# A four-block graph network kernel: one-pass leaky slopes, transposed head columns, stacks through device memory, and LayerNorm scaling on ScalarE

### Which function is being tuned?

```python
# block 0: one-head graph attention, slope 0.2
Wh = x @ W; e = Wh @ a_src [:, :, None] + Wh @ a_dst [:, None, :]
x = layernorm(x + softmax(mask(leaky_relu(e, 0.2))) @ Wh)
# block 1: eight-head attention, head size 32, masked by adj
x = layernorm(x + softmax(mask(q @ k.T / sqrt(32))) @ v @ Wo.T + bo)
# block 2: four-head graph attention (slope 0.01, elu), a second one over the
# four heads' 1024 features, elu, feed-forward, inner layernorm with gamma, beta
h = elu(gat4(x)); o = elu(gat1(h)); y = relu(o @ w1 + b1) @ w2 + b2 + o
x = layernorm(x + layernorm(y) * gamma + beta)
# block 3: message passing
x = layernorm(x + deg * (x @ Wi.T + b) + adj @ (x @ Wj.T))
```

### Which lines change?

- Edge scores: the leaky slope, before a scaled copy on ScalarE and a maximum on VectorE, is one Prelu on ScalarE; the row maximum is negated in the reduction.
- The two columns of source and target scores are kept in the widened `wh` and `wh3` tiles and split with them, instead of in tiles and by operations of their own.
- The four heads' source and target scores of block 2 are made transposed in one 128-row tile `eT` (high parts in its first half, low in its second), and `g2a` adds them by selector matrices: six matmuls instead of eleven.
- The q and k stacks go out to device memory (four stores of 256 KB a pair) and come back (six loads of 256 KB), instead of 24 copies of 64 KB inside SBUF.
- The scaling of four of the five LayerNorms moves from VectorE to ScalarE; GpSimd makes its offset with two more small operations.
- The tiles are laid out anew, and the issue order of all engines is another.

```diff
+        spilled = nc.dram_tensor("spilled", [NG, 2, 2, P, C * G * P], F32, kind="Internal").ap()
...
+            def spill(name):
+                def fn(g):
+                    src = g.qq if name == "q" else g.kk
+                    for k, half in enumerate(("_hi", "_lo")):
+                        sp.wait_ge(S[name + half], g.all)
+                        sp.dma_start(spilled[g.i, "qk".index(name), k], f(src[k][:]).rearrange("p c n -> p (c n)")) \
+                          .then_inc(S[spilling(g, name)], 16)
+                return fn
...
             def stack(name, order):
                 def fn(g):
-                    src, to = (g.qq, g.qs) if name == "q" else (g.kk, g.ks)
-                    sp.wait_ge(S[name + "_hi"], g.all)
-                    sp.wait_ge(S[name + "_lo"], g.all)
+                    to = g.qs if name == "q" else g.ks
+                    sp.wait_ge(S[spilling(g, name)], 64 if name == "q" else 32)
...
                     for j, which in enumerate(order):
-                        for r in range(R):
-                            sp.dma_start(f(to[DH * j:DH * (j + 1), r]), f(src[which][DH * r:DH * (r + 1)])) \
-                              .then_inc(S[f"stack{g.i}"], 16)
+                        sp.dma_start(f(to[DH * j:DH * (j + 1)]).rearrange("p r c n -> p r (c n)"),
+                                     spilled[g.i, "qk".index(name), which].rearrange("(r p) f -> p r f", r=R)) \
+                          .then_inc(S[f"stack{g.i}"], 16)
...
# GpSimd, inverse root of a LayerNorm
-                pool.wait_ge(S[n + "_rs"], g(1, 2))
+                if k == 2:
+                    pool.wait_ge(S[n + "_rs"], g(1, 2))
+                    nc.gpsimd.tensor_tensor(rs, ve, pow_t[:], ALU.pow).then_inc(S[n + "_rs"], 1)
+                    return
+                nc.gpsimd.tensor_tensor(g.off[:, k], g.mv[:, k, :, 0], minus_t[:], ALU.mult).then_inc(S[n + "_rs"], 1)
+                pool.wait_ge(S[n + "_rs"], g(1, 4))
                 nc.gpsimd.tensor_tensor(rs, ve, pow_t[:], ALU.pow).then_inc(S[n + "_rs"], 1)
+                pool.wait_ge(S[n + "_rs"], g(3, 4))
+                nc.gpsimd.tensor_tensor(g.off[:, k], g.off[:, k], rs, ALU.mult).then_inc(S[n + "_rs"], 1)
...
# ScalarE
-                high(n + "_m", g.nth(n + "a" + b), m, z, n.replace("g", "z") + "_ps", scale=slope)
+                high(n + "_m", g.nth(n + "a" + b), m, z, n.replace("g", "z") + "_ps", ACT.Prelu, alpha=slope)
...
+            def normed(k, name, rows_of):
+                def fn(g):
+                    act.wait_ge(S[f"n{k}_rs"], g(4, 4))
+                    rows_ = rows_of(g)
+                    for b in range(G):
+                        last = nc.scalar.activation(rows_[:, b], rows_[:, b], ACT.Identity, scale=g.rs[:, k, b:b + 1], bias=g.off[:, k, b:b + 1])
+                    last.then_inc(S[name], 1)
+                return fn
...
+            def er(g):
+                high("er_hi", g.all, g.eT[:], g.bank(1, slice(0, G * P)), "er_ps")
...
# VectorE
-            def leaky(g, n, z, m, small, b=""):
+            def top_of(g, n, m, small, b=""):
                 dve.wait_ge(S[n + "_m"], g.nth(n + "b" + b))
-                V.tensor_tensor(m, m, z, ALU.max).then_inc(S[n + "_l"], 1)
-                dve.wait_ge(S[n + "_l"], g.nth(n + "b" + b, 2, 1))
-                V.tensor_reduce(small(0), m, AX, ALU.max).then_inc(S[n + "_l"], 1)
-                dve.wait_ge(S[n + "_l"], g.nth(n + "b" + b, 2, 2))
-                V.tensor_scalar(small(1), small(0), -1.0, None, ALU.mult).then_inc(S[n + "_top"], 1)
+                V.tensor_reduce(small(1), m, AX, ALU.max, negate=True).then_inc(S[n + "_top"], 1)
...
             def er(g):
-                dve.wait_ge(S["er_ps"], g.all)
-                e = g.bank(1, slice(0, G * 2 * H2)).rearrange("p (g e) -> p g e", g=G)
-                V.tensor_copy(g.e2[0], e).then_inc(S["ec2"], 1)
-                dve.wait_ge(S["ec2"], g.all)
-                V.tensor_tensor(g.e2[1], e, f(g.e2[0]), ALU.subtract).then_inc(S["ed2"], 1)
+                low_half = g.eT[P // 2:P]
+                low("er_lo", g.all, low_half, g.bank(1, slice(0, G * P))[P // 2:P], low_half, "er_hi")
...
             def wh_(b):
                 def fn(g):
-                    edge_columns(g, "wh", "0", g.e0, g.wh, b)
+                    low("wh_lo", g.nth(f"wh_{b}"), g.wh[1][:, b], g.bank(b, slice(0, D + 2)), g.wh[0][:, b], "wh_hi")
...
# TensorE: er
-                for b in range(G):
-                    last = natural(g, 1, b * 2 * H2, 2 * H2, g.bT, b, WA)
-                last.then_inc(S["er_ps"], 1)
+                transposed(g, 1, 0, WA, g.bT).then_inc(S["er_ps"], 1)
# TensorE: g2a
-                    pe.wait_ge(S["ed2"], g.all)
-                    edges(g, b, part(g.e2, ALL, b, slice(0, H2)), part(g.e2, ALL, b, slice(H2, 2 * H2)), mask2_r[:]).then_inc(S["z2_ps"], 1)
+                    pe.wait_ge(S["er_lo"], g.all)
+                    if g.first:
+                        pe.wait_ge(S["cols_ready"], 1)
+                    T_.matmul(g.bank(b), ident_b[:], mask2_r[:].rearrange("p h n -> p (h n)"), start=True, stop=False)
+                    T_.matmul(g.bank(b), g.eT[:, node(b)], src_cols[:].rearrange("p h n -> p (h n)"), start=False, stop=False)
+                    for h in range(H2):
+                        last = T_.matmul(g.bank(b, slice(h * P, (h + 1) * P)), pick_dst[:, h:h + 1].to_broadcast([P, P]),
+                                         g.eT[:, node(b)], start=False, stop=h == H2 - 1)
+                    last.then_inc(S["z2_ps"], 1)
```

More of the change, by code:

```diff
@@ L27 @@
 SLOPE0, SLOPE2 = 0.2, 0.01
-STACK = 16 * 2 * 3 * R
+STACK = 16 * 2 * 3
 SCALE = 1.0 / float(np.sqrt(DH))
@@ L54 @@
     "SP": """
-        stq.0 stk.0 stq.1 stk.1 stq.2 stk.2 stq.3 stk.3 out.0 out.1 out.2 out.3""",
+        stq.0 ldq.0 stk.0 ldk.0 stq.1 ldq.1 stk.1 ldk.1 stq.2 ldq.2 stk.2 stq.3 ldk.2 ldq.3 stk.3 ldk.3 out.0 out.1 out.2 out.3""",
     "POOL": """
-        x0.0 Wq.0 x0.1 Wk.0 Wv.0 x0.2 Wo.0 n0.0 xr.0 Wh.0 n0.1 x0.3 Wout.0 n0.2 xr.1 xr.2 w1.0 w2.0 W3.0 n0.3 xr.3 n1.0 x2.0
-        xb.0 n1.1 x2.1 xb.1 n1.2 g2c0.0 g2c1.0 g2c0.1 x2.2 xb.2 g2c1.1 n1.3 g2c0.2 hh0.0 g2c1.2 hh1.0 hh2.0 hh0.1 hh3.0 g2c0.3
@@ L87 @@
-    "PE": """
[L88 to L97, removed]
+        Wq.0 x0.0 wh_0.0 x0.1 Wk.0 wh_1.0 g0b.0 g0c.0 wh_0.1 Wv.0 wh_1.1 pt0.0 x0.2 Wo.0 Wh.0 wh_0.2 g0b.1 wh_1.2 g0c.1 n0b.0
@@ new lines @@
+        pt0.1 x0.3 g0b.2 x1T.0 g0c.2 q.0 Wout.0 pt0.2 wh_0.3 k.0 n0b.1 wh_1.3 x1T.1 g0b.3 v.0 q.1 g0c.3 pt0.3 v.1 w1.0 w2.0
+        n0b.2 k.1 x1T.2 e0.0 W3.0 p0.0 q.2 n0b.3 k.2 x1T.3 e1.0 e0.1 p1.0 q.3 p0.1 v.2 e1.1 e2.0 k.3 e2.1 p1.1 p2.0 e0.2 v.3
+        e3.0 e1.2 p0.2 p3.0 e3.1 p2.1 e0.3 p1.2 p0.3 oT.0 e1.3 p3.1 p1.3 n1b.0 e2.2 x2.0 x2T.0 oT.1 p2.2 er.0 e2.3 e3.2 p2.3
+        e3.3 g2b0.0 p3.2 n1b.1 g2b1.0 x2.1 x2T.1 p3.3 g2c0.0 er.1 g2c1.0 oT.2 g2b0.1 oT.3 g2d0.0 g2d1.0 g2c0.1 g2b1.1 gx0.0
@@ new lines @@
+        g2c1.1 n1b.2 gx1.0 g2d0.1 x2T.2 g2d1.1 hT0.0 hT1.0 hh0.0 gx0.1 n1b.3 hT2.0 er.2 hh1.0 gx1.1 hh2.0 hT3.0 x2T.3 x2.2
+        hT0.1 hh3.0 g2b0.2 hh0.1 hT1.1 g2b1.2 er.3 g2c0.2 hT2.1 hh1.1 g2c1.2 wh3_0.0 hT3.1 g2d0.2 hh2.1 wh3_1.0 hh3.1 g2b0.3
+        g2c0.3 g2d1.2 g3b.0 wh3_0.1 g2b1.3 g3c.0 gx0.2 g2c1.3 pt3.0 wh3_1.1 x2.3 gx1.2 g3b.1 g2d0.3 av3.0 g2d1.3 g3c.1 hT0.2
+        hT1.2 hh0.2 gx0.3 pt3.1 hT2.2 hh1.2 o3T.0 gx1.3 av3.1 hT3.2 hh2.2 hh3.2 f1.0 hT0.3 f1h.0 hh0.3 hT1.3 o3T.1 hh1.3 hT2.3
@@ new lines @@
+        wh3_0.2 hT3.3 hh2.3 hh3.3 wh3_1.2 g3b.2 g3c.2 wh3_0.3 pt3.2 f1.1 av3.2 f1h.1 wh3_1.3 o3T.2 g3b.3 n3b.0 g3c.3 f1.2 pt3.3
+        f1h.2 av3.3 x3T.0 o3T.3 mm0.0 n3b.1 f1.3 f1h.3 mm1.0 x3T.1 mm0.1 n3b.2 x3T.2 mm1.1 n3b.3 mm0.2 x3T.3 mm1.2 mm0.3 mm1.3
+        n4b.0 n4b.1 n4b.2 n4b.3""",
+    "DVE": """
+        masks.0 W0.0 wh_0.0 wh_1.0 g0b.0 g0c.0 wh_0.1 wh_1.1 pt0.0 av0.0 n0.0 wh_0.2 g0b.1 wh_1.2 Pa0.0 g0c.1 Pa1.0 pt0.1 g0b.2
+        x1T.0 g0c.2 av0.1 n0.1 q.0 pt0.2 wh_0.3 Pa2.0 k.0 wh_1.3 x1T.1 av0.2 g0b.3 n0.2 v.0 q.1 g0c.3 Pa3.0 s0.0 pt0.3 v.1 k.1
+        av0.3 x1T.2 n0.3 Po0.0 s1.0 e0.0 p0.0 q.2 k.2 x1T.3 o0.0 s0.1 e1.0 s2.0 Po1.0 e0.1 p1.0 q.3 p0.1 s1.1 Po2.0 v.2 o1.0
+        e1.1 o0.1 Po3.0 s2.1 k.3 s0.2 e2.0 e2.1 p1.1 p2.0 s3.0 s1.2 e0.2 o1.1 v.3 o2.0 s3.1 e3.0 e1.2 p0.2 p3.0 s0.3 e3.1 o3.0
+        e0.3 p2.1 p1.2 o0.2 s1.3 oT.0 p0.3 p3.1 o2.1 e1.3 o1.2 wo.0 n1.0 o0.3 s2.2 p1.3 o3.1 b3.0 s3.2 o1.3 e2.2 x2T.0 oT.1
+        s2.3 p2.2 er.0 e2.3 s3.3 wo.1 n1.1 e3.2 o2.2 p2.3 g2b0.0 p3.2 e3.3 o2.3 g2b1.0 x2T.1 p3.3 o3.2 g2c0.0 er.1 o3.3 g2c1.0
+        oT.2 g2b0.1 oT.3 g2d0.0 g2d1.0 wo.2 n1.2 g2c0.1 g2b1.1 gx0.0 wo.3 g2c1.1 gx1.0 g2d0.1 x2T.2 g2d1.1 n1.3 hT0.0 hT1.0
+        gx0.1 hT2.0 er.2 gx1.1 hT3.0 x2T.3 hT0.1 g2b0.2 hT1.1 g2b1.2 g2c0.2 hT2.1 er.3 g2c1.2 wh3_0.0 g2d0.2 hT3.1 wh3_1.0
+        g2b0.3 g2c0.3 g2d1.2 g3b.0 wh3_0.1 g2b1.3 g3c.0 gx0.2 g2c1.3 wh3_1.1 pt3.0 gx1.2 g3b.1 g2d0.3 av3.0 g2d1.3 hT0.2 hT1.2
```

(61 more changed lines are left out.)

103 lines of the change are left out of this document (35 added, 68 removed).

### What did one profiled run look like?

How to read it: one execution, slowest core, us unless ns; L and a number is a source line. 1 busy time by engine, 2 the same in 40 slices (tenths; PEclk the granted TensorE clock), 3 DMA queues, 4 the chain that set the end, 5 groups by cost and what they waited for, 6 DMA issues and landing times. The chain is left out here.

```text
span 270.4 us, 4549 instructions; the slowest of 8 cores (263.3 to 270.4 us)
## 1 busy us (share of the span) xinstructions
PE 211.2 (78%) x1536; PEld 196.8 (73%) x1536; DVE 202.0 (75%) x587; ACT 150.5 (56%) x442; POOL 103.3 (38%) x109
## 2 busy tenths in 40 slices
PE   0018684764978599999999999999999997867660
PEld 0018584754978599899998999999999996755440
DVE  0585689899979556778877975856564489999995
ACT  1114747215765563793697698988777637431210
POOL 1081597107800000042354244538235535643532
PEclk9999799597999869999999999999999999999996
DMA  6999703234333443000000000000000000000004
GB/s 147 277 347 305 245 2 99 68 87 104 95 99 88 106 106 88 4 0 4 0 0 2 2 2 0 2 1 2 0 0 2 1 2 0 0 2 1 0 0 155
DMA packets 9255, 16.55 MB, mean 61 GB/s; under 512 B 2064, under 2 KB 4368, under 8 KB 8720
## 3 DMA queue, kind: packets, MB, share of 16 engines
q1 hardware_dynamic: 9232, 16.26, 21.0%
HBM read 8.92 MB, written 1.05 MB: 37 GB/s over the span
## 5 line engine op out<-in xcount | busy, mean ns | idle before, releaser
L399 POOL TENSOR_TENSOR n_ve<-n_mv,eps_t 128x2 f32<-128x2 f32 x20 | 4.3, 217 | 85.1 <-DVE n_mv L797 85.1
L437 POOL TENSOR_TENSOR hT_lo<-he,hT_hi 128x512 fp32r<-128x512 f32 x16 | 20.6, 1290 | 20.7 <-ACT hT_hi L610 20.6
L551 ACT ACTIVATE sm<-ps,s1neg 128x128 f32<-128x128 f32 x64 | 22.6, 372 | 10.0 <-DVE s1neg L862 10.0
L266 PE MATMUL ps<-w_lo,xT_hi 128*128 128x258 f32 x16 | 6.6, 414 | 19.8 <-DVEq L726 19.4
L945 DVE SCALAR_TENSOR_TENSOR he<-he,ps 128x512 f32<-128x512 f32 x16 | 10.9, 683 | 11.2 <-ACT he L484 11.1
L266 PEld LDWEIGHTS ps<-w_lo,xT_hi 128*128 128x128 f32 x16 | 4.5, 283 | 20.0 <-issue 19.4
L266 PE MATMUL ps<-val_lo,pT_hi 128*128 128x128 f32 x64 | 17.7, 277 | 1.0 <-DVE pT_lo L765 0.9
L266 PE MATMUL ps<-w_lo,hT_hi 128*128 128x258 f32 x64 | 18.4, 287 | 0.2 <-POOL hT_lo L437 0.2
L484 ACT ACTIVATE wh_hi<-ps 128x256 fp32r<-128x256 f32 (+1 forms) x20 | 8.5, 424 | 17.6 <-PE ps L268 12.6
L266 PE MATMUL ps<-hT_lo,w_hi 128*128 128x256 f32 x64 | 18.3, 285 | 0.0
L268 PE MATMUL ps<-hT_hi,w_hi 128*128 128x256 f32 x64 | 18.1, 283 | 0.0
(11 more groups left out here) (235 smaller groups left out, 913.9 us busy)
## 6 DMA issues: line engine op xcount, KB each, us to landing
qs<-xT_hi SPq DMA_DIRECT2D x32, 64.0 KB, 2.0
ks<-kk_hi SPq DMA_DIRECT2D x32, 64.0 KB, 2.0
xt<-in_x_t SPq DMA_DIRECT2D x4, 256.0 KB, 11.1
xn<-in_x_n SPq DMA_DIRECT2D x4, 256.0 KB, 12.7
raw_Wqkvo<-in_weights SPq DMA_DIRECT2D x1, 1024.0 KB, 8.1
att_h<-in_att_rows SPq DMA_DIRECT2D x2, 512.0 KB, 11.3
raw_Wh<-in_weights SPq DMA_DIRECT2D x1, 1024.0 KB, 14.5
raw_Wout<-in_weights SPq DMA_DIRECT2D x1, 1024.0 KB, 18.2
```

What stands on the lines that cost most here:

```text
L266: nc.tensor.matmul(dst, a[0], b[1], start=start, stop=False)
L399: nc.gpsimd.tensor_tensor(ve, var, eps_t[:], ALU.add).then_inc(S[n + "_rs"], 1)
L437: nc.gpsimd.tensor_tensor(g.hT[1][:, h], g.he[:, h % 2].rearrange("p (c n) -> p c n", c=C), f(g.hT[0][:, h]), ALU.subtract).then_inc(S["h_ ...
L551: last = nc.scalar.activation(g.sm[:, r], g.bank(u % 2, slice(r * P, (r + 1) * P)), ACT.Exp, bias=g.s1neg[:, u % 2, r:r + 1], scale=SCALE, ...
```

### How long did it take before?

| what | value |
|---|---|
| median of three runs | 278.14 us |
| the profiled execution's own time | 272.19 us |
| its span, slowest core | 270.4 us |
| spans of the eight cores | 263.3 to 270.4 us |
| TensorE matmul / weight load busy | 211.2 (78%) / 196.8 us (73%) |
| VectorE busy | 202.0 us (75%) |
| ScalarE busy | 150.5 us (56%) |
| GpSimd busy | 103.3 us (38%) |
| mean granted TensorE clock | 0.954 |

### What was predicted before the run?

The prediction took SyncE's queue of stack copies, then TensorE, then VectorE to bound the kernel. Savings of 8 us (stacks), 7 (TensorE), 5 (VectorE) and 2 (start) sum to 22 us: from 278.1 to 256 us, range 246 to 268.

### Faster or slower?

The kernel now needs 4.1% less time.

The changed kernel takes 265.71 us (median of four, 261.9 to 283.87) against 276.14 us for the kernel before on the same chip. The ratio is 0.959, with a 95% interval of 0.947 to 0.972: 4% faster. The ratio goes by the undisturbed executions (261.9 and 263.3 us after); in the slowest of the four, one die's cores were some 20 us longer than the other's, at a granted clock of 0.78 to 0.82.

A forecast was written before the change was run, and what follows sets the result against it.

The forecast's parts named there:

- the terms ahead of the end: Before the end stage: 8 us from the stacks, 7 us from TensorE's matmuls, 2 us at the start.
- 5 us for this term: Near the end, where VectorE is full: losing the maximum and LayerNorm scaling saves some 7 us, of which 5 counted.
- two norms and one maximum for four pairs: Near the end: VectorE work removed, 0.73 us a pair and norm and 0.69 us a maximum, some 7 us.
- 8 us for the stacks: From about 58 to 106 us: 10 issues a pair instead of 24 shorten the gaps between pairs, 8 us together.
- 7 us for TensorE's fewer matmuls: Full TensorE stage, about 108 to 216 us: 5 us from eight edge-score blocks, 2 us from fewer head-column products.
- 2 us at the start: At the kernel's start: 2 us saved, added to the sum without further detail.
- the queue set the pace of the middle: From about 58 to 106 us: SyncE's almost unbroken copy issues set a pace of 16.3 us a pair.
- 2 to 3 us off each of three gaps: Between pairs in the SyncE-queue stage: each gap shrinks 2 to 3 us after the added trip, 8 us together.
- the size of the term: Full TensorE stage: six matmuls instead of eleven a block of edge scores save 5 us over eight blocks.
- 26.84 busy of 27 us: From about 108 to 216 us: TensorE is full and sets the time.
- The rival of the forecast: Stacks' serial trips cost four pairs 6 us each, ScalarE could eat TensorE's 7 us: about 285 us; slower chance 0.05.

### Why the prediction came out as it did

The forecast was 256 us in a range of 246 to 268, as a sum of 22 us; measured were 265.7 us, 4% faster than the kernel before. The direction and the range held, and the sum was twice the gain. That the time fell within the range owes something to luck: the terms ahead of the end didn't come as they were priced, and the new order, which the forecast put at nothing, costs 31 us by itself and decides what each part is worth.

**The main cause of the measured gain is that the lighter operations pay in the order that was made with them.** With the new order alone the kernel took 305.9 us, 31 us more than before; with the five lighter parts in that order it took 265.7 us, 40 us less. One of them put back at a time in the new order cost, by the ratios, 9 us (edge sums), 11 us (stacks) and 17 us (LayerNorm scaling). Four of them were put alone into the kernel before, and none gained: 1.001 (stacks), 1.005 (edge sums), 1.005 (one-pass slope) and 1.057 (scaling). Two things are not shown. No run has all the parts in the old order, so the old order may have had a use for them together. And the new layout of tiles was never tested by itself.

**By place, about half of the gain is in the end of the kernel.** The span fell by 9.1 us. From the last pair's final edge scores (the mark) to the end it shows 47.1 us before and 40.4 us after. In the new order alone this end took 44.9 us, but there 149 instead of 170 matmuls lie behind the mark, and VectorE has 40.9 us of work instead of 42.9: these 2.2 us are for the most part work moved ahead of the mark. The other 4.5 us are won in the same order and behind the same mark, and 4.2 of them come from ScalarE's scaling: with the scaling back on VectorE the end took 44.6 us. VectorE is then busy 40.3 of 44.6 us there, and 32.0 of 40.4 with the scaling on ScalarE. The forecast had 5 us for this term, by the same reason, and it was right in cause and size. (Its own figures, two norms and one maximum for four pairs, add up to 8.6 us and not to some 7.)

**The step that failed is the adding up of parts ahead of the end.** The forecast counted 8 us for the stacks, 7 us for TensorE's fewer matmuls and 2 us at the start, 17 us together; the mark came 2.4 us earlier, or some 4.6 us with the moved work. Each was priced as if the rest would close up behind it. It doesn't: every engine works through a fixed list.

- Stacks by way of device memory put alone into the kernel before: ratio 1.001. The last k stack was asked for 13.6 us earlier, and on the slowest core the scores that need it began 0.65 us earlier. That the queue set the pace of the middle, as the forecast read from its unbroken issues, was wrong for the old order: TensorE waited for k stacks only 5.1 us in all, three times, while the forecast took 2 to 3 us off each of three gaps. In the new order the same copies inside SBUF make it wait 16 to 17 us and the trips through memory 11.0 us, and there the part is worth 11 us. A full queue isn't a wait until the engine behind it gets there first.
- The six-matmul edge sums put alone into it: ratio 1.005. One block took 0.85 instead of 1.65 us in the changed kernel, so the size of the term was right (8 x 0.80 = 6.4 us for the blocks); in the old order they became 6.6 us of idle TensorE, mostly waiting for VectorE. The forecast took 26.84 busy of 27 us as proof that TensorE alone bound the stage. The Trainium skill, Perfetto Trace Analysis, "Identifying the Most-Contended Engine", says that the busy share of matmuls is not a good measure of how close TensorE is to its limit, and to take that of the weight loads, or the arithmetic done against the peak, instead. The trace agrees only in part: weight loads were busy 55.98 of the same 60 us where matmuls were 59.57, which is less, but still looks full.
- The one-pass slope put alone into it took 11.6 us of operations from VectorE and no time: ratio 1.005.
- The 2 us at the start had no row behind them. The first attention scores start at 58.2 us instead of 58.8.

**What gave back the early start.** In the changed kernel the last pair's first scores start at 99.4 us instead of 109.6, 10.2 us earlier, more than the 8 us of the forecast, and the mark comes only 2.4 us earlier. Two things stand between. First, the new order brings these scores forward past other work: TensorE was busy for 69.6 us ahead of them before and for 60.3 after, so some 9 us of its work are left for later. Second, on the slowest core it then ran at the lower of its two levels, 1.2 GHz: the granted clock is 0.50 for the 10.6 us from 99.4 us on, where 50 matmuls were recorded, and was 1.00 in the kernel before from 100 us on. At half clock 10.6 us hold the work of 5.3 us, an estimate from these rows. The cores bear it out: the one core of the changed kernel whose clock was 1.00 from 88 to 116 us ended at 251.6 us, the seven others, at 0.70 to 0.88, at 256.8 to 261.4 us.

I first took the 4.7 us wait for the last k stack, out to memory and back in series, as the cause of that clock. When the load no longer waited for the store (and brought q in place of k), the slowest core still had 0.61 and then 0.50 until 110 us, after a pause of 1.7 us; but four of its eight cores now had a clock of 1.00 from 88 to 116 us, where the changed kernel had one. The Trainium skill, TensorE: Matmul & The Clock Gate, "HAM oscillation — how this bites in real kernels", describes how a wait for a DMA lets the clock fall to the lower level for the work behind it. The seven cores of the changed kernel that waited 2.5 to 4.7 us for one k stack look like that, and the one that waited at most 1.5 us kept its clock; the slowest core without the wait shows that there is more to it here. With one execution of each kernel the wait's part is likely and not shown, and what else lowers the clock at this place stays open.

**The rival of the forecast**, 285 us by waits in series for the stacks' trips, did not come about, though its mechanism is there: the store and the load of the last k stack took 6.5 and 5.0 us on the chain that ended last. It was outweighed: with the copies inside SBUF again, in the new order, the kernel took 276.9 us, 11 us more.

### What carries over to other kernels?

Where every engine works through a fixed list, a part's duration is worth only what the lists can close up: before adding up savings, find for each the wait that ends last behind it, and expect nothing from a busy engine or a full queue alone. Undoing a part in the final order measures the order as much as the part (here 9 to 17 us for parts that alone gave nothing or cost time), so test a part both ways, the order by itself, and the parts together in the old order, which is the run that is missing here. The one stretch in which a simple sum held was the end, where one engine was busy nine tenths of the time and nothing came behind it. A mark for splitting the span must have the same work behind it in both kernels. And a reading of the clock from the slowest core is to be held against the other seven.

### What did the runs show of the hardware?

- TensorE stayed at a granted clock of 0.50 for 16 us with its records showing it busy for all of them (16.00 of 16.00 us, 76 matmuls from 94 to 110 us on the slowest core, with the stacks changed alone), after a stretch in which it was busy 8.10 of 10 us.
- The cores of one execution differ in this: from 88 to 116 us the changed kernel had a granted clock of 1.00 on one core and 0.70 to 0.88 on the seven others, and that one core ended at least 5 us before them (251.6 us against 256.8 to 261.4).
- A 256 KB trip out to device memory took 2.0 to 6.5 us to land and one back 3.0 to 6.1 us, some 4.2 in the median; a 64 KB copy inside SBUF took 2.0 us to land in the median. What filled the queue was the issue: some 0.6 us for each such copy against some 0.4 us for most stores and loads, of four times the size.
- ScalarE takes 0.59 us to scale 128x256 with two per-row operands, VectorE 0.40. In the end before, ScalarE was busy 13.9 of 47.1 us and VectorE 42.9, so the longer operation on ScalarE fitted there.
